# A graph layer's normalization scaled one super at a time on GpSimd, with gathers dealt out evenly and a new pass order on VectorE

## The diff under test

- POOL: `scale` takes a super (128 x 432) in one instruction behind `rstd`. A super's gathers are issued before its scaling, counted by tiles: two, two, three, two instead of three, three, three, none; 38 instead of 39 ahead.
- DVE: `total_squares` moves one step later and stands second, `centre` third.
- Index loads: 67 rows are loaded as 64 and 3, 31 as 16 and 15. `next_dst` is no longer loaded: PE shifts a column with a matrix (`shift`), which POOL makes.
- SP: the third group is stored behind the first super's edge rows, and `load_firsts` first reads one super's registers, then seven, then eight.
- PE and DVE place the destination columns behind the first of three look-ups.

```
+    MORE = (WHOLE - P) // 16 * 16
...
             eng.dma_start(ends_tm[:, i, 0, :], by_tile[0:P, :]).then_inc(done, 16)
             eng.wait_ge(pad_set, 1)
-            eng.dma_start(ends_tm[0:WHOLE - P, i, 1, :], by_tile[P:WHOLE, :]).then_inc(done, 16)
+            eng.dma_start(ends_tm[0:MORE, i, 1, :], by_tile[P:P + MORE, :]).then_inc(done, 16)
+            eng.dma_start(ends_tm[MORE:WHOLE - P, i, 1, :], by_tile[P + MORE:WHOLE, :]).then_inc(done, 16)
...
-            sp.dma_start(dst_pm[PAD_P:EP, :], full[PAD_P:EP, :]).then_inc(dst_in, 16)
+            sp.dma_start(dst_pm[PAD_P:EK, :], full[PAD_P:EK, :]).then_inc(dst_in, 16)
+            sp.dma_start(dst_pm[EK:EP, :], full[EK:EP, :]).then_inc(dst_in, 16)
...
-            sp.wait_ge(pad_set, 3)
-            sp.dma_start(next_dst_i[0:EP, :], dst[EC:E].rearrange("(p t) -> p t", t=1)[0:(EP - 1) * EC + 1:EC, :],
-                         allow_slow_non_contiguous=True).then_inc(next_in, 16)
...
             def store_rows(g):
+                if g != 1:
+                    store_groups(g)
+
+            def store_groups(g):
                 for q in new_groups(g):
...
-                count = min(LOADED * SUPER, NB - b)
+                supers = 1 if g == 0 else LOADED - 1 if g == 1 else LOADED
+                count = min(supers * SUPER, NB - b)
...
-                if g % LOADED == 0:
+                if g == 1 or g % LOADED == 0:
                     load_firsts(g)
...
+                if g == 0:
+                    store_groups(1)
...
-            def scale_block(g, k):
-
-                n, blocks, jj = shape_of(g)
-                v, m = g % BODY, slice(k * jj, (k + 1) * jj)
-                if k == 0:
-                    pool.wait_ge(rstd_ready, g + 1)
-                y = by_node(ys, g, v)[:, m, :]
-                last = pool.tensor_tensor(y, y, rstd[0:n, v % SMALL, m].unsqueeze(2).broadcast_to([n, jj, D]), ALU.mult)
-                if k == blocks - 1:
-                    last.then_inc(normed, 1)
+            def scale(g):
+
+                n, blocks, jj = shape_of(g)
+                v, m = g % BODY, blocks * jj
+                pool.wait_ge(rstd_ready, g + 1)
+                y = by_node(ys, g, v)
+                pool.tensor_tensor(y, y, rstd[0:n, v % SMALL, 0:m].unsqueeze(2).broadcast_to([n, m, D]),
+                                   ALU.mult).then_inc(normed, 1)
+
+            def tiles_for(v):
+
+                return min(EC, GROUP * GROUPS_FIRST - (-v * GROUP * BODY_GROUPS // BODY))
...
             for g in range(NS):
-                until = min(EC, GROUP * groups_for(g + LEAD))
-                for t in range(gathered, until if g == 0 else gathered):
-                    gather_xsrc(t)
-                    gathered += 1
-                for k in range(shape_of(g)[1]):
-                    if gathered < until:
-                        gather_xsrc(gathered)
-                        gathered += 1
-                    if g < NS - LAST_SCALED:
-                        scale_block(g, k)
+                for gathered in range(gathered, tiles_for(g + LEAD)):
+                    gather_xsrc(gathered)
+                gathered = tiles_for(g + LEAD)
+                if g < NS - LAST_SCALED:
+                    scale(g)
...
+            pe.wait_ge(dst_floated, 1)
+            pe.matmul(bank[7][:, 0:1], shift[:, :], dst_rows[:, 0:1], start=True, stop=True).then_inc(next_shifted, 1)
...
-            walk(dve, ((6, total_sum), (-1, less_high_x), (6, centre), (-1, less_middle_x),
-                       (4, less_high_msg), (-1, make_onehot), (7, invert), (7, scale_last), (4, less_middle_msg),
-                       (6, total_squares)), looped=False)
+            walk(dve, ((6, total_sum), (7, total_squares), (6, centre), (-1, less_high_x), (-1, less_middle_x),
+                       (4, less_high_msg), (-1, make_onehot), (7, invert), (7, scale_last), (4, less_middle_msg)), looped=False)
```

More of the change, by code:

```diff
@@ L486, in gnn_resnorm_kernel @@
         first_dst = sb("first_dst", [P, 1])
-        next_dst_i = sb("next_dst_i", [P, 1], I32)
+        shift = sb("shift", [P, P])
         next_dst = sb("next_dst", [P, 1])
@@ L548, in gnn_resnorm_kernel @@
         src_in = sem("src_in")
-        next_in = sem("next_in")
+        next_shifted = sem("next_shifted")
+        dst_floated = sem("dst_floated")
         early_attr_in = sem("early_attr_in")
@@ L813, in _ @@
             pool.memset(ident[:, :], 0.0).then_inc(const_base, 1)
+            pool.memset(shift[:, :], 0.0).then_inc(const_base, 1)
             pool.iota(int_row[:, :], pattern=[[BLOCK, NG * BG]], base=0, channel_multiplier=0).then_inc(consts, 1)
@@ L822, in _ @@
             pool.iota(short_node_i[:, :], pattern=[[1, RJ], [RJ, RP]], base=0, channel_multiplier=0).then_inc(consts, 1)
+            pool.wait_ge(const_base, 2)
             pool.iota(reach_i[:, :], pattern=[[STEP, NG * BG // SUPER]], base=REACH - P, channel_multiplier=0).then_inc(consts, 1)
+            pool.affine_select(out=shift[:, :], in_=shift[:, :], pattern=[[-1, P]], compare_op=ALU.not_equal,
+                               fill=1.0, base=-1, channel_multiplier=1).then_inc(consts, 1)
             def gather_xsrc(t):
@@ L873, in _ @@
             turn_ends(0, src_turned)
+            pe.wait_ge(consts, 8)
+            pe.wait_ge(dst_floated, 1)
+            pe.matmul(bank[7][:, 0:1], shift[:, :], dst_rows[:, 0:1], start=True, stop=True).then_inc(next_shifted, 1)
             pe.wait_ge(holder_ready, 1)
             for i in range(NG):
+                if i == 1:
+                    turn_ends(1, dst_turned)
                 pe.matmul(bank[i][0:BG, 0:EC + 1], holder[:, i * BG:(i + 1) * BG], dst_rows[:, :],
                           start=True, stop=True).then_inc(rows_ready, 1)
-            turn_ends(1, dst_turned)
             pe.wait_ge(fell_ready, 1)
@@ L1000, in _ @@
             act.activation(warm[:, :], eps[:, :], ACT.Sqrt)
-            act.wait_ge(src_in, 48)
+            act.wait_ge(src_in, 64)
             load_attributes(act, 0, EARLY_GROUPS * GROUP, early_attr_in)
@@ L1077, in _ @@
             dve.memset(dst_pm[PAD_P:P, :], FAR).then_inc(pad_set, 1)
-            dve.memset(next_dst_i[:, :], FAR).then_inc(pad_set, 1)
             dve.memset(rows[:, WHOLE, D:D + DE], 0.0).then_inc(pad_set, 1)
@@ L1090, in _ @@
             note(dve.tensor_copy(ident_b[:, :], ident[:, :]))
-            dve.wait_ge(src_in, 48)
+            dve.wait_ge(src_in, 64)
             dve.tensor_copy(ends_rows[:, 0, 0, :], ends_tm[:, 0, 0, :])
@@ L1095, in _ @@
             dve.tensor_copy(src_cols[:, :], bank[5][:, 0:EC]).then_inc(src_placed, 1)
[L1096 to L1099, removed]
+            dve.wait_ge(dst_in, 64)
+            dve.tensor_copy(dst_rows[:, 0:EC], dst_pm[:, :]).then_inc(dst_floated, 1)
+            dve.wait_ge(dst_floated, 1)
             note(dve.tensor_copy(first_dst[:, :], dst_rows[:, 0:1]))
             note(dve.memset(first_dst[0:1, :], -1.0))
+            dve.wait_ge(next_shifted, 1)
+            note(dve.scalar_tensor_tensor(out=next_dst[:, :], in0=ident[:, P - 1:P], scalar=float(FAR), in1=bank[7][:, 0:1],
+                                          op0=ALU.mult, op1=ALU.add))
             note(dve.tensor_scalar(past_next[:, :], bound_row[:, :], next_dst[:, 0:1], None, ALU.is_gt))
@@ L1106, in _ @@
                                      op0=ALU.is_gt, op1=ALU.subtract).then_inc(holder_ready, 1)
-            dve.wait_ge(ends_dst_in, 48)
+            dve.wait_ge(ends_dst_in, 64)
             dve.tensor_copy(ends_rows[:, 1, 0, :], ends_tm[:, 1, 0, :])
@@ L1120, in _ @@
                                   ALU.add).then_inc(first_ready, 1)
-            dve.wait_ge(dst_turned, 1)
-            dve.tensor_copy(rows[:, :, D + DE], bank[6][:, 0:EC]).then_inc(dst_placed, 1)
+                if i == 0:
+                    dve.wait_ge(dst_turned, 1)
+                    dve.tensor_copy(rows[:, :, D + DE], bank[6][:, 0:EC]).then_inc(dst_placed, 1)
             dve.wait_ge(first_turned, NG)
```

## The computation

```
x_i = x[dst];  x_j = x[src]
h   = relu(concat([x_i, x_j, edge_attr]) @ W1 + b1)      # 128 -> 128
msg = h @ W2 + b2                                        # 128 -> 48
out = segment_sum(msg, dst, num_segments=N_NODES)
y   = x + out
return (y - mean(y)) / sqrt(var(y) + 1e-5)               # per node
```

## The kernel as it stood

| | us |
|---|---|
| median of 3 runs | 438.09 |
| all runs | 431.93, 440.96, 438.09 |
| the profiled execution | 431.9 |
| its span in the trace | 430.1 |
| busy: PE / PEld / DVE | 374.7 / 327.8 / 391.6 |
| busy: ACT / POOL | 282.3 / 322.0 |

### Profiler output for the unedited kernel

The page is one execution under the profiler, slowest core; times in us unless marked ns, Lnnn a source line. Parts: engine busy times, 40 slices in busy tenths (PEclk is TensorE's granted clock), DMA queues, the critical chain, the costliest instruction groups (busy, mean ns, idle before and its releaser), DMA issues.

```text
span 430.1 us, 18237 instructions
## 1 busy us (share of the span) xinstructions
PE 374.7 (87%) x6800; PEld 327.8 (76%) x6800; DVE 391.6 (91%) x1028; ACT 282.3 (66%) x791; POOL 322.0 (75%) x463
## 2 busy tenths in 40 slices
PE   1229799989989999999898999999999999999990
PEld 1117689878878888888787888888888888889880
DVE  4832799979989999999999999999999999999884
ACT  1015577857767777777676777777777777777762
POOL 3777757979778898898876889888898898833341
PEclk9999899999999999999999999999999999999995
DMA  3556878678879788778877677977877877765123
GB/s 73 129 91 118 158 140 171 138 174 167 196 150 187 165 176 192 159 169 177 188 145 170 150 153 164 211 150 173 179 170 172 172 159 199 150 153 155 49 84 103
DMA packets 165665, 66.39 MB, mean 154 GB/s; under 512 B 95275, under 2 KB 165616, under 8 KB 165616
## 3 DMA queue, kind: packets, MB, share of 16 engines
q1 hardware_dynamic: 154442, 59.62, 60.5%
q0 software_dynamic: 6272, 4.83, 9.1%
q10 hardware_dynamic: 4902, 1.38, 1.4%
HBM read 38.46 MB, written 27.33 MB: 153 GB/s over the span
## 4 chain that ended last, share of the span: by engine, by line
DVE 54%; issue 11%; PE 9%; DMA 8%; SPq 8%; POOL 7%; ACT 1%; DVEq 0%; ACTq 0%
DVE onehot L1193 10%; DVE x_rest L1199 9%; DVE x_low L1204 9%; DVE total L1160 7%; DVE sq_total L1211 7%; POOL rows L831 6%; DVE msg_rest L1176 4%; SPq L776 4%; DVE msg_low L1183 3%; DMA rows<-in_x_dram,src_cols 3%; DMA xs<-in_x_dram 3%; DVE rstd L1221 2%; DMA edge_table<-rows 2%; DVE ys L1169 2%; SPq L758 2%
## 5 line engine op out<-in xcount | busy, mean ns | idle before, releaser
L831 POOL DMA_INDIRECT rows<-in_x_dram,src_cols x196 | 200.5, 1023 | 41.7 <-issue 32.7
L841 POOL TENSOR_TENSOR ys<-ys,rstd 128x144 f32<-128x144 f32 x255 | 119.3, 482 | 57.2 <-DVE rstd L1221 54.6
L1022 ACT ACTIVATE onehot_t<-bank 128x384 bf16<-128x384 bf16 (+1 forms) x261 | 118.2, 495 | 32.4 <-PE bank L904 29.7
L904 PEld LDWEIGHTS bank<-ident_b,onehot 128*128 128x128 bf16 (+1 forms) x782 | 56.4, 100 | 53.8 <-issue 35.3
L983 PEld LDWEIGHTS bank<-w,hid_t 128*128 128x128 f32 x522 | 91.6, 189 | 0.5
L904 PE MATMUL bank<-ident_b,onehot 128*128 128x128 bf16 (+1 forms) x782 | 74.2, 223 | 18.3 <-DVE onehot L1193 16.8
L1193 DVE TENSOR_SCALAR onehot<-node_of,cat 128x384 bf16<-128x384 f16 x260 | 80.4, 362 | 8.0 <-DMA cat<-edge_table 7.9
L1010 ACT ACTIVATE cat_t<-bank 128x384 f32<-128x384 f32 (+1 forms) x88 | 42.8, 487 | 64.3 <-PE bank L898 64.3
L983 PE MATMUL bank<-w,hid_t 128*128 128x48 f32 x522 | 82.3, 239 | 0.0
L952 PE MATMUL bank<-cat_t,w 128*128 128x384 f32 (+1 forms) x176 | 79.3, 533 | 0.2 <-ACT cat_t L1010 0.2
L1199 DVE TENSOR_TENSOR x_rest<-xs 128x432 f32<-128x432 f32 (+1 forms) x88 | 62.4, 709 | 14.3 <-DMA xs<-in_x_dram 14.3
(11 more groups left out here) (101 smaller groups left out, 832.2 us busy)
## 6 DMA issues: line engine op xcount, KB each, us to landing
out_dram<-ys SPq DMA_DIRECT2D x43, 432.0 KB, 4.4
xs<-in_x_dram SPq DMA_DIRECT2D x82, 216.0 KB
cat<-edge_table SPq DMA_DIRECT2D x261, 40.5 KB
edge_table<-rows SPq DMA_DIRECT2D x65, 121.5 KB
rows<-in_x_dram,src_cols POOLq DMA_INDIRECT x196
rows<-in_edge_attr_dram SPq DMA_DIRECT2D x28, 96.0 KB
xs<-in_x_dram ACTq DMA_DIRECT2D x4, 216.0 KB
rows<-in_edge_attr_dram ACTq DMA_DIRECT2D x1, 384.0 KB, 5.1
```

The costliest lines, as they stand in the source:

```text
L831: pool.indirect_dma_start(rows[:, t, 0:D], None, x[:, :], bass.IndirectOffsetOnAxis(ap=src_cols[:, t:t + 1], axis=0)).then_inc(xsrc_in[s], 16)
L841: last = pool.tensor_tensor(y, y, rstd[0:n, v % SMALL, m].unsqueeze(2).broadcast_to([n, jj, D]), ALU.mult)
L904: last = pe.transpose(onehot_ps[k % 2][0:n, j * P:(j + 1) * P], onehot[:, v, k, j * n:(j + 1) * n], ident_b[:, :])
L1022: act.activation(onehot_t[0:n, v % SMALL, k, 0:jj * P], onehot_ps[k % 2][0:n, 0:jj * P], ACT.Copy).then_inc(onehot_t_ready, 1)
```

## Measured

The kernel now needs 4.7% less time.

| | median us | lowest to highest, runs |
|---|---|---|
| before | 437.97 | 431.93 to 440.96, 4 |
| after | 415.66 | 413.21 to 417.9, 4 |

The ratio is 0.953, 95% interval 0.942 to 0.965: faster. A ratio leaves out executions more than 1.5% above the fastest of their kernel, so it can differ from the ratio of the medians. The forecast was 412, within 401 to 432. Two later series timed the changed kernel again beside other kernels: 425.38 (0.972, 0.966 to 0.978) and 417.09 (0.963, 0.951 to 0.974), while the kernel before stayed at 437.06 and 438.12. So it is faster each time, but its own times differ by 2.3%. The profiled execution of after took 417.9 us, the slowest of its four; that of before, 431.9, the fastest of its four. The traces explain 14.0 us.

What follows compares the result with a forecast made beforehand. DVE was taken as the bound at 4.384 us per super, PE next at 4.03. From 431.9 us, 24.6 for intervals and 1.1 for the start gave 406.2 profiled; 6.2 carried over gave 412, range 401 to 432.

Steps and rivals of the forecast that it cites:

- POOL's part: POOL per super: one scaling of 1.03 us plus 2.25 gathers need 3.88 us, within 3.5 and 4.1, under PE's 4.03.
- DVE's part: DVE per super: 3.81 us alone, as no pass is added or dropped, plus 0.09 for overlap, so 3.90.
- the 0.34: On DVE, once in four supers, the late scaling overlaps x_rest by 0.34 us, 0.09 a super.
- SP and the gathers: SP's queue: DVE's waits on late node loads stay at 4.0 us, 0.05 per interval; intervals of 4.08, 24.6 us less.
- one of the signs: Wrong if POOL never waits for rstd, DVE waits on xs through the middle, or two-input passes stay stretched in most supers.
- The start: Ahead of the first gathers: split index loads land sooner, 1.1 us less, between 0 and 2.5.
- nothing, or 1.6 if SP were behind: SP's start: register loads moved behind the first super's rows into waits for gathers cost nothing, or 1.6 us.
- nothing, or 0.5 more: The drain: sq_total stands one place earlier than ys, costing nothing or 0.5 us more.
- The 6.2 carried: Median of before lies 6.2 us above its profiled run; added to 406.2 us to forecast 412.
- The gather chain as the pace: Rival: the loop from POOL's gathers over the table to DVE holds intervals at 4.25; median 426 us; chance 0.18.
- POOL as the bound: Rival: POOL needs 4.40 us per super, only the start is won; median 437 us; chance 0.13.
- The stalled DVE: Rival: x_rest meets the long scaling each super, DVE needs 4.84 us, 37 us more, 468 profiled; chance 0.07.

Runs made afterwards that it cites:

- s5_old_order: s4_ahead_start with DVE's pass order of the kernel before: 405.49 us, ratio 0.937.
- s4_ahead_start: The changed kernel with the edits of s1_ahead and s3_start joined: 404.34 us, ratio 0.935.
- s1_ahead: The changed kernel with each store issued one super earlier from super 16 on and gathers one super further ahead: 408.75 us, ratio 0.937.
- s2_lead: The changed kernel with the gathers one super further ahead alone: 422.38 us, ratio 0.968.
- s3_start: The changed kernel with SP's register loads and third group's store put back as before the change, split index loads kept: 419.6 us, ratio 0.960.
- a_again: The changed kernel, unaltered, timed again beside three variants: 425.38 us, ratio 0.972.

## Review

### Why the prediction was right, and where it was not

**POOL's part: right.** The scaling was put at 1.03 us and took 0.915; gathers 1.06 against 1.03. The need is 0.915 + 0.16 + 2.25 x 1.06 + 0.38 = 3.84 (forecast 3.88), under PE's 4.03, and POOL waits for `rstd` as foretold.

**DVE's part: under PE, but by less than the sum said.** 3.90 was forecast and 3.89 is the commonest step. But the forecast's 3.90 was 3.81 and 0.09 for a scaling that overlaps `x_rest` once in four supers, while 3.89 is a step without any overlap: after the last gather too a step takes 384.38 - 380.48 = 3.90. There `x_low` starts 0.64 behind `x_rest`, which now stands right in front of it; in the old order `ys` stood between, and the two steps took 206.91 - 205.88 = 1.03, 0.51 each (s5_old_order). "No pass is added or dropped, so alone a step stays at 3.81" left that 0.13 out. Two overlaps come on top. The forecast's own, the scaling on `x_rest`, is rare in after: 1 of 51 between 130 and 340 us takes 0.83 instead of 0.60. In s4_ahead_start, at the pace that was forecast, 9 of 52 do, and 0.23 takes the place of the 0.34. The other is in no term of the sum. Timelines of after: DVE's three one-hots in two steps, and POOL's gather beside the second.

```profile
303.70 0.77 DVE L1207 TENSOR_SCALAR onehot<-node_of,cat 128x384 bf16<-128x384 f16 x3
...
307.59 0.99 DVE L1207 TENSOR_SCALAR onehot<-node_of,cat 128x384 bf16<-128x384 f16 x3
```

```profile
307.02 1.25 POOL L843 DMA_INDIRECT rows<-in_x_dram,src_cols  x1 [0.31 <-issue]
```

In 17 of 50 steps between 130 and 340 us one of the three takes 0.53 instead of 0.31, and the step 4.11. Each of the 17 stands beside a gather and ends 0.08 or 0.09 us behind it, as if it waited for its end. Most one-hots beside a gather are not held, and what decides stays open. 17 times 0.22 over 50 is 0.07 a super, so by this estimate DVE needs 3.96 in after. In s4_ahead_start, where it hardly waits, its steps average 4.00: DVE and PE are nearly level there.

**SP and the gathers: the step that failed.** The prediction left DVE's `xs` waits at 4.0 us in all; they became 16.9 us, 15 times, in the same window. Waits of after, 58 to 376 us:

```profile
DVE x_rest L1213 <- DMA xs<-in_x_dram: 16.9, 15, 2.2
```

That DVE waits on `xs` through the middle is one of the signs by which the prediction said it would be wrong. It looked at SP's wait for gathers and not at the next one in the queue, the landing of a store, 4.7 us and more, which shows once gathers come early and the step shrinks to 4.0. So an interval came out at 4.195 instead of 4.08: 81 x 0.115 = 9.3 us. s1_ahead, against s2_lead, shows that the landing was the cause: with it out of the way the interval is 4.058, under the 4.08 of the forecast, and PE is busy throughout.

**The start: failed by 2.0 us.** The index loads did better than the 1.1 taken. First gather of before, then the chain of waits of after, as in the earlier trace rows:

```profile
8.38 1.14 POOL rows L831
```

```profile
2.62 1.39 DMA ends_tm<-in_src_dram
...
5.85 1.14 POOL rows L843
...
20.26 3.12 DMA rows<-in_x_dram,src_cols
...
23.84 4.52 SPq L764
```

The last index load lands after 1.39 us instead of 4.68, and the first gather starts 2.5 us earlier (5.85 against 8.38). The Trainium skill, "DMA: Bandwidth & Descriptors", "Why a DMA increments its semaphore by 16 and not by 1", gave the 2.5, and the trace agrees. But the moved register loads, "nothing, or 1.6 if SP were behind", cost 4.52 us on the chain. The second one does not stand in a wait for gathers but behind it, between the first super's rows and the second's: it starts when the gather has landed, and DVE waits 8.4 us for these rows. Super 0 came 0.9 later instead of 1.1 earlier. One pair of profiles can't tell 0.9 from nothing: with the start of before, `total` of super 0 stands at 52.3 to 54.0 in five profiles, with the start of the change at 53.4 to 55.3 in six. With SP's old start back it stands at 50.65, 50.12 and 49.75 (s3_start, s4_ahead_start, s5_old_order), so the moved register load and store cost what the rest of the start brought. The split loads, the shifted column and the order of look-ups were not run apart.

**The sum and the carry.** For the profiled execution 406.2 was forecast and 417.9 measured: 9.3 from the intervals, 2.0 from the start, 0.5 from the drain, the "nothing, or 0.5 more" of the forecast (22.9 us behind super 81's `total` in the new order, 22.5 in before and s5_old_order). The 6.2 carried for the fast profiled run made the median look better met (412 against 415.66) than the working was: the profiled run of after is its slowest, and the carry had no ground in the trace.

**The rivals.** The gather chain as the pace, with 4.25 and 426 us, is near what a_again shows (4.280, 425.38) and had 0.18. Its loop was right, its link was not: SP waits for the store, not for gathers. POOL as the bound came true only with three scalings. The stalled DVE did not come: a stretched `x_rest` of 1.61 us is seen in s5_old_order, once in four steps, as POOL catches up between. The Trainium skill, "SBUF — State Buffer", "Who interferes with whom", gives the shared port to whichever instruction starts first, for its whole length. The length agrees, 1.61 being 0.59, the scaling's 0.92 and 0.10; who waits does not, by the recorded starts: `x_rest` is recorded 0.21 us ahead of the scaling, and it is the one held. The records of neighbouring DVE passes overlap by 0.08, so a recorded start need not be when the pass begins to read; this stays open.

### What to carry to other kernels

When the busiest engine is relieved, look in the queue that feeds it at every wait behind the one you know, and compare each latency with the new, shorter step. A store that is needed one step later and lands after some 5 us cost SP 6.6 us of 210 at a step of 4.4, and 29.2 at 4.2. Issuing it a step earlier, with the gathers one super further ahead, gave 16.6 us in one series (13.6 against the earlier gathers alone), where the change itself gave 11.7. An instruction that is queued behind a wait is not hidden in it: price it in full.

### What was not expected of the hardware

- A register load by SP takes 2.5 to 2.8 us for 24 values in the middle and took 4.52 for 21 values at the start, in all six profiles that have it there. Later in the start, ahead of super 8, 24 values took 1.82, and 1.63 in the kernel before.
- A one-hot on DVE takes 0.31 us, but in after 17 of 150 between 130 and 340 us took 0.53, each ending just behind a gather of POOL; in s5_old_order none did.
- One scaling of 128 x 432 on POOL costs 0.915 us; three of 128 x 144 cost 1.44 beside DVE's passes, and 1.20 beside reductions alone.
- The same program took 415.7, 425.4 and 417.1 us in three series, while the median of the kernel before moved by 0.25% over all four. That a pace set by store landings makes this spread is argued, not shown.
